# Gathers of 127, 126, 125, 124 and 120 rows by POOL, and 18 single rows by SP, in the last group of each round of a message-passing layer

## The chip, the cores and the metric

The kernel runs on one core of one Trainium2 chip. The metric is the device time of one execution in microseconds (us). Engines in this text: TensorE (PE; its weight loads are PEld), VectorE (DVE), ScalarE (ACT), GpSimd (POOL) and SyncE (SP).

## What is computed

One layer of a graph network on 6250 nodes with 4 x 64 features each and 200000 edges, sorted by their receiving node. Per edge, a small network of three silu layers turns 16 radial numbers into four weights per channel (`tpw`). They are multiplied with the sender's projected features and with four angular numbers, and summed over the receiver's edges. Then come a polynomial per node, a norm over all nodes, the residual and a layer norm. Cut to what matters here:

```python
up0 = h0 @ W_up0;  up1 = einsum('ncx,cd->ndx', h1, W_up1)      # once per node
tpw = (silu(silu(silu(rbf @ M1) @ M2) @ M3) @ M4).reshape(-1, 4, C)
x0 = up0[snd];  x1 = up1[snd]                                  # the gather: one row of 256 floats per edge
m0e = tpw[:, 0] * x0 * sh0[:, None] + tpw[:, 3] * einsum('ecx,ex->ec', x1, sh1) * inv3
m1e = tpw[:, 1][:, :, None] * x0[:, :, None] * sh1[:, None, :] + tpw[:, 2][:, :, None] * x1 * sh0[:, None, None]
msg0 = segment_sum(m0e, rcv);  msg1 = segment_sum(m1e, rcv)
# per node: W_lin, polynomial, WB, Wsc; then norms over the nodes, residual, layer norm
```

## The kernel before

**Stages.** A first stage projects the nodes and writes the rows `up_rows` (each 256 floats, 1 KB) to HBM. The second, `edges_near`, is nearly the whole time. A last stage, `finish`, does the norms and the output.

**Tiling of the edges.** A tile is 128 edges, one on each partition. A group is `TG` = 8 tiles, 1024 edges; there are 196 groups. A round is `SLOTS` = 4 groups; there are 49 rounds. Group g = 4 i + u uses slot u of four buffers each for the indices (`idx[u]`), the angular numbers (`sh[u]`), the radial numbers (`rbf[u]`) and the gathered rows (`X[u]`).

**Who does what for a group.** Each engine has its own queue of instructions, and the engines meet by semaphores written out by hand.

- SP (L430 to L435) waits until the products of group g - 4 are done (`prod_done`), then issues three loads for group g (`load_edges`, L173 to L175). Each adds to `loaded[u]`.
- POOL (L443 to L452) waits for `loaded[u]` and for the products of group g - 4, and issues eight indirect DMAs (L449), one per tile, each fetching 128 rows of `up_rows` to `X[u][:, t, :]` by the indices in `idx[u][:, t:t + 1]`. Each adds 16 to `gathered[u]`.
- TensorE (L524) does, in one step, the hidden layers of group g + 1 (L465, L470, L475), the last layer `tpw` of group g (L488), the sums of group g - 1 (L506, L509) and the shift to nodes of group g - 2 (L520). L465 waits for `loaded` of group g + 1. Because this step of TensorE runs while VectorE is at the products of group g - 1, L465 wants the load of a group about two groups ahead of the products.
- ScalarE does the silu and copies the strips (L573, L578).
- VectorE (L649) adds the sums of group g - 2 to the nodes (L647, at an address that it reads from SBUF into a register at L643), then multiplies `tpw` with the gathered rows, four times L633 and twice L637 (`products`, L627), then makes the marks for the next group (L623, L612, L616). The first product of a group waits for all eight gathers, `gathered[u]` (L630).
- From the second half on, one node tile per round is worked off between these (`node...`), with pieces of VectorE work inside the groups u = 1, 2 and 3.

All engines run the same order: two rounds written out, a loop, one round, a loop, and the last round (`run_steps`, L80).

Of the kernel before, what the change touches and what calls it, by code (L numbers as in the profile page):

```python
# [12 lines left out]
P = 128  # L13
# [3 lines left out]
TG = 8  # L17
GE = TG * P
SLOTS = 4
BANKS = 4  # L20
STRIP = P // BANKS
NEAR = 24
REACH = 88
OWN_DOTS = 2
EPS = 1e-5

# [30 lines left out]
def first_tile(bank):  # L58

    return 4 * (bank % 2) + 2 * (bank // 2)  # L60
# [7 lines left out]
def at_least(engine, semaphore, value):  # L68

    if isinstance(value, int) and value <= 0:  # L70
        return
    engine.wait_ge(semaphore, value)

def clear(engine, passed):

    engine.sem_inc(passed, 1)

def run_steps(engine, step, sz, extra):  # L80

    last = sz.rounds - 1
    for g in range(2 * SLOTS):
        step(g // SLOTS, g % SLOTS, None)
    with engine.Fori(2, sz.node_from) as i:
        for u in range(SLOTS):
            step(i, u, None)
    for u in range(SLOTS):
        step(sz.node_from, u, 0)  # L90
    with engine.Fori(sz.node_from + 1, last) as i:
        for u in range(SLOTS):
            step(i, u, i - sz.node_from)
    for u in range(SLOTS):
        step(last, u, last - sz.node_from)
    for g in range(sz.groups, sz.groups + extra):
        step(g // SLOTS, g % SLOTS, None)
# [26 lines left out]
def slot_of(i, u, ahead=0):  # L124

    return i + (u + ahead) // SLOTS, (u + ahead) % SLOTS

def build(nc, x_cm, src_idx, dst_pt, dst_rows, first_dst, sh_in, rbf_in, w_up_dram, table_dram, out, sz):

    G = sz.groups
    with ExitStack() as top:
# [45 lines left out]
        with ExitStack() as ctx:  # L178
# [90 lines left out]
            def _(dve):  # L269
                nc.vector.memset(ones[:, :], 1.0)  # L270
                nc.vector.memset(eps_col[:, :], EPS).then_inc(dve_step, 1)

# [103 lines left out]
def edges_near(nc, block, sz, up_dram, load_edges, idx, sh, rbf, loaded, parts, lane_row, rel, strip_at, base_i,  # L376
               misfit, sums, node):

    G = sz.groups
    w_m1, w_m2, w_m3, w_m4 = parts["w_m1"], parts["w_m2"], parts["w_m3"], parts["w_m4"]  # L380
    with ExitStack() as ctx:
        def sb(name, shape, dt=F32):
            return ctx.enter_context(nc.sbuf_tensor("near_" + name, shape, dt))
# [4 lines left out]
        def sem(name):  # L388
            return ctx.enter_context(nc.semaphore("near_" + name))

        X = [sb(f"X{s}", [P, TG, F]) for s in range(SLOTS)]
# [23 lines left out]
        prod_done = sem("prod_done")  # L416
        marked, hot_done = sem("marked"), sem("hot_done")
        summed, strips_out = sem("summed"), sem("strips_out")
        shift_done, shifted, added = sem("shift_done"), sem("shifted"), sem("added")
        gathers_cleared = sem("gathers_cleared")  # L420

        n_in = 3

# [4 lines left out]
        @block.sync  # L428
        def _(sp):
            def step(i, u, k):  # L430
                g = SLOTS * i + u
                if isinstance(g, int) and g < SLOTS:
                    return
                at_least(sp, prod_done, BANKS * (g - SLOTS + 1))
                load_edges(sp, g, u)  # L435

            with chosen(sp):
                run_steps(sp, step, sz, 0)
                sp.wait_ge(added, G)

        @block.gpsimd
        def _(pool):
            def step(i, u, k):  # L443
                g = SLOTS * i + u
                pool.wait_ge(loaded[u], 16 * n_in * (i + 1))
                at_least(pool, prod_done, BANKS * (g - SLOTS + 1))
                clear(pool, gathers_cleared)
                for t in range(TG):
                    pool.indirect_dma_start(  # L449
                        out=X[u][:, t, :], out_offset=None, in_=up_dram[:, :],  # L450
                        in_offset=bass.IndirectOffsetOnAxis(ap=idx[u][:, t:t + 1], axis=0),
                    ).then_inc(gathered[u], 16)  # L452

            with chosen(pool):
                run_steps(pool, step, sz, 0)
# [149 lines left out]
        @block.vector  # L605
        def _(dve):
            def make_hot(g, i, u):

                dve.wait_ge(loaded[u], 16 * n_in * (i + 1))
                at_least(dve, hot_done, g)  # L610
                at_least(dve, summed, g - 1)
                nc.vector.tensor_tensor(marks, lanes[:, 0:NEAR].unsqueeze(1).to_broadcast([P, TG, NEAR]),  # L612
                                        rel[:, bass.ds(g * TG, TG)].unsqueeze(2).to_broadcast([P, TG, NEAR]),
                                        ALU.is_equal).then_inc(marked, 1)
                dve.wait_ge(marked, g + 1)
                nc.vector.tensor_tensor(hot[u % 2][:, :, :, :],  # L616
                                        marks.unsqueeze(2).to_broadcast([P, TG, 4, NEAR]),
                                        sh[u][:, :, :].unsqueeze(3).to_broadcast([P, TG, 4, NEAR]),
                                        ALU.mult).then_inc(hot_done, 1)

            def make_shift(g, u):
                at_least(dve, shifted, g - 1)
                nc.vector.tensor_tensor(shift[u % 2][:, :], lanes,  # L623
                                        strip_at[:, bass.ds(g, 1)].to_broadcast([P, REACH]),
                                        ALU.is_equal).then_inc(shift_done, 1)

            def products(g, i, u, b):  # L627
                t = slice(first_tile(b), first_tile(b) + 2)
                if b == 0:
                    dve.wait_ge(gathered[u], 16 * TG * (i + 1))  # L630
                    at_least(dve, summed, g - 1)
                dve.wait_ge(mm4, BANKS * g + b + 1)
                nc.vector.tensor_tensor(prod[u % 2][:, t, 0::7, :], tpw_ps[b][:, :, 0::3, :],  # L633
                                        X[u][:, t, 0:C].unsqueeze(2).to_broadcast([P, 2, 2, C]), ALU.mult)
                x1 = X[u][:, t, C:F].rearrange("p t (k c) -> p t k c", k=3)
                for n in range(2):
                    done = nc.vector.tensor_tensor(prod[u % 2][:, t, 1 + 3 * n:4 + 3 * n, :],  # L637
                                                   tpw_ps[b][:, :, 1 + n:2 + n, :].to_broadcast([P, 2, 3, C]),
                                                   x1, ALU.mult)
                done.then_inc(prod_done, 1)  # L640

            def add_nodes(g):
                first = dve.value_load(base_i[0:1, bass.ds(g, 1)], min_val=0, max_val=sz.rows - REACH)  # L643
                here = sums[:, :, bass.ds(first, REACH)]
                dve.wait_ge(shifted, g + 1)
                at_least(dve, added, g)
                nc.vector.tensor_tensor(here, node_ps, here, ALU.add).then_inc(added, 1)  # L647

            def step(i, u, k):  # L649
                g = SLOTS * i + u  # L650
                static = isinstance(g, int)
                here = not (static and g >= G)
                ni, nu = slot_of(i, u, 1)
                if not (static and g < 2):
                    add_nodes(g - 2)
                if k is not None and u == 3:
                    node.contract(dve, k, 0, acc, 8)
                if here:
                    for b in range(BANKS):
                        products(g, i, u, b)  # L660
                        if k is not None and u in (1, 2):
                            node.contract(dve, k, 0, acc, BANKS * (u - 1) + b)
                    make_shift(g, u)
                if k is not None and u == 0 and not (static and k == 0):
                    node.add_up(dve, k - 1)
                if not (static and g + 1 >= G):
                    make_hot(g + 1, ni, nu)

            with chosen(dve):
                nc.vector.memset(sum_ps[:, :], 0.0)  # L670
                nc.vector.tensor_copy(lanes, lane_row[:, 0:REACH]).then_inc(ready, 1)
                dve.wait_ge(ready, 1)
                make_hot(0, 0, 0)
                run_steps(dve, step, sz, 2)
                node.add_up(dve, sz.early - 1)
                for k in range(sz.early, sz.tiles):
                    for part in range(9):
                        node.contract(dve, k, k % 2, acc, part)
                for k in range(sz.early, sz.tiles):
                    node.add_up(dve, k)  # L680

def edges_any(nc, block, sz, up_dram, sums_dram, dst_pt, dst_rows, load_edges, idx, sh, rbf, loaded, parts,
# [7 lines left out]
    with ExitStack() as ctx:  # L691
# [196 lines left out]
        def _(act):  # L888
# [19 lines left out]
            def dot_products(i, u, tiles):  # L908

                g = SLOTS * i + u  # L910
                if isinstance(g, int) and g < OWN_DOTS:
                    return
# [67 lines left out]
        def _(dve):  # L980
# [34 lines left out]
            def sum_first(g, u):  # L1015

                if isinstance(g, int) and g < OWN_DOTS:

# [7 lines left out]
                else:  # L1026
                    dve.wait_ge(dots_done, g - OWN_DOTS + 1)
                nc.vector.tensor_tensor(dot01[:, :, :], dots[u % 2][:, :, 0, :], dots[u % 2][:, :, 1, :],
# [524 lines left out]
```

## Time and profile before

| | us |
|---|---|
| two runs | 2115.21, 2121.63 |
| their median | 2118.42 |
| the profiled execution | 2116.3 |
| its span, first to last instruction | 2114.4 |
| mean granted TensorE clock | 0.961 |

| engine | busy, us | share of the span |
|---|---|---|
| PE | 1836.5 | 87% |
| DVE | 1491.8 | 71% |
| POOL | 1494.4 | 71% |
| PEld | 1019.2 | 48% |
| ACT | 536.5 | 25% |

A row of the costliest groups reads: line, engine, operation, what is written from what, how many, then busy time in us and mean ns of one, then how long its engine was idle just before such instructions, and what ended most of that. "issue" is idle time for which the profile shows nothing waited for. The busy share is a mean over the whole; what bounds the kernel is read from waits.

### The profile page before, as it was taken

To read this page: it belongs to the slowest core of one execution; us is meant where nothing else is said; L and a number is where in the kernel's file an instruction comes from. 1 tells how busy PE (TensorE), PEld (TensorE's weight loads), DVE (VectorE), ACT (ScalarE), POOL (GpSimd) and SP (SyncE) were. 2 spreads that over 40 slices of the span, in tenths; PEclk is the share of its full clock that TensorE was granted. 3 is DMA by queue.
4 is the path that set the end of the run, shared out by engine and by line. 5 is a ranking of instruction groups with operands and counts; after the bars stand their busy time and mean duration, and the time that the engine had idled before them with its cause. 6 is when DMAs were issued, how large, how long until landed. Compare 5 with 4: busy or idle time off the path is not lost. (4 is left out here: it accounts for less than half of the span.)

```text
span 2114.4 us, 52302 instructions
## 1 busy us (share of the span) xinstructions
PE 1836.5 (87%) x18546; PEld 1019.2 (48%) x18546; DVE 1491.8 (71%) x3645; ACT 536.5 (25%) x1056; POOL 1494.4 (71%) x1577
## 2 busy tenths in 40 slices
PE   5988898888888888888889999999999999999945
PEld 5444444444444444444445555455555555555533
DVE  4567666666666666666667777777777777777748
ACT  2222222222222222222222222222222222222227
POOL 2777777777777777777777777777777777777700
PEclk8899999999999999999999999999999999999975
DMA  8343333333333334334333433433343333333313
GB/s 299 108 115 113 114 114 113 114 113 114 112 114 113 114 114 113 114 113 114 114 113 114 116 114 113 114 114 114 112 115 114 113 114 114 114 114 113 111 16 124
DMA packets 161824, 245.13 MB, mean 116 GB/s; under 512 B 85360, under 2 KB 104944, under 8 KB 161776
## 3 DMA queue, kind: packets, MB, share of 16 engines
q0 software_dynamic: 75264, 205.62, 33.2%
q1 hardware_dynamic: 79904, 32.36, 5.8%
q10 hardware_dynamic: 6608, 6.55, 0.9%
q8 instruction: 24, 0.39, 0.1%
q14 instruction: 24, 0.20, 0.0%
HBM read 231.29 MB, written 13.11 MB: 116 GB/s over the span
## 5 line engine op out<-in xcount | busy, mean ns | idle before, releaser
L449 POOL DMA_INDIRECT near_X<-up_rows,idx x1568 | 1482.7, 946 | 518.6 <-issue 515.5
L637 DVE TENSOR_TENSOR near_prod<-near_tpw_ps,near_X 128x384 f32<-128x384 f32 x1568 | 794.0, 548 | 0.0
L633 DVE TENSOR_TENSOR near_prod<-near_tpw_ps,near_X 128x256 f32<-128x256 f32 x784 | 327.8, 418 | 530.5 <-DMA near_X<-up_rows,idx 515.2
L573 ACT ACTIVATE near_hid<-near_hid_ps 128x512 f32<-128x512 f32 x588 | 351.1, 597 | 1085.4 <-PE near_hid_ps L475 572.7
L488 PE MATMUL near_tpw_ps<-table,near_hid 64*128 64x256 f32 x3136 | 451.9, 407 | 0.0
L506 PE MATMUL near_sum_ps<-near_prod,near_hot 128*24 128x256 f32 x3136 | 250.6, 391 | 203.8 <-DVE sums L647 203.8
L488 PEld LDWEIGHTS near_tpw_ps<-table,near_hid 64*128 64x128 f32 x3136 | 274.7, 189 | 195.6 <-issue 153.7
L509 PE MATMUL near_sum_ps<-near_prod,near_hot 128*24 128x128 f32 x9408 | 339.3, 277 | 0.0
L509 PEld LDWEIGHTS near_sum_ps<-near_prod,near_hot 128*24 128x24 f32 x9408 | 278.5, 105 | 69.1 <-issue 2.4
L506 PEld LDWEIGHTS near_sum_ps<-near_prod,near_hot 128*24 128x24 f32 x3136 | 61.0, 101 | 422.2 <-issue 400.4
L475 PE MATMUL near_hid_ps<-near_hid,table 128*128 128x512 f32 x392 | 234.4, 682 | 1.4 <-ACT near_hid L573 1.4
L465 PE MATMUL near_hid_ps<-rbf,table 32*128 32x512 f32 x392 | 221.5, 645 | 6.9 <-issue 6.1
L470 PE MATMUL near_hid_ps<-near_hid,table 128*128 128x512 f32 x392 | 222.5, 650 | 0.7 <-ACT near_hid L573 0.7
L616 DVE TENSOR_TENSOR near_hot<-near_mark_ps,sh 128x768 f32<-128x768 f32 x196 | 187.7, 957 | 6.8
L520 PEld LDWEIGHTS near_sum_ps<-near_shift,near_strips 128*128 128x128 f32 x784 | 102.3, 190 | 148.3 <-ACT near_strips L578 113.9
L578 ACT ACTIVATE near_strips<-near_sum_ps 128x256 f32<-128x256 f32 x196 | 75.1, 383 | 345.0 <-PE near_sum_ps L509 321.5
L520 PE MATMUL near_sum_ps<-near_shift,near_strips 128*128 128x88 f32 x784 | 132.9, 292 | 1.0 <-ACT near_strips L578 1.0
L470 PEld LDWEIGHTS near_hid_ps<-near_hid,table 128*128 128x128 f32 x392 | 58.8, 189 | 67.1 <-issue 64.5
L647 DVE TENSOR_TENSOR sums<-near_sum_ps,sums 128x176 f32 x196 | 66.9, 342 | 26.3 <-issue 18.2
L475 PEld LDWEIGHTS near_hid_ps<-near_hid,table 128*128 128x128 f32 x392 | 61.5, 198 | 46.5 <-issue 42.0
L465 PEld LDWEIGHTS near_hid_ps<-rbf,table 32*128 32x128 f32 x392 | 57.8, 184 | 54.3 <-issue 51.5
L612 DVE TENSOR_TENSOR near_mark_ps<-near_mark_ps,rel 128x192 f32<-128x192 f32 x196 | 70.0, 357 | 0.0
(128 smaller groups left out, 693.7 us busy)
## 6 DMA issues: line engine op xcount, KB each, us to landing
near_X<-up_rows,idx POOLq DMA_INDIRECT x1568
rbf<-rbf_in_dram SPq DMA_DIRECT2D x196, 64.0 KB
x<-x_cm_dram SPq DMA_DIRECT2D x12, 512.0 KB, 11.0
up_rows<-up_sb ACTq DMA_DIRECT2D x12, 512.0 KB, 4.9
out_dram<-fin_y SPq DMA_DIRECT2D x12, 512.0 KB, 2.9
idx<-src_idx_dram SPq DMA_DIRECT2D x196, 4.0 KB
sh<-sh_in_dram SPq DMA_DIRECT2D x196, 16.0 KB
table<-table_dram SPq DMA_DIRECT2D x1, 998.0 KB, 9.7
```

The source lines that it names most:

```text
L449: pool.indirect_dma_start(out=X[u][:, t, :], out_offset=None, in_=up_dram[:, :], in_offset=bass.IndirectOffsetOnAxis(ap=idx[u][:, t:t + 1] ...
L465: nc.tensor.matmul(hid_ps[:, :], w_m1[rows, :], rbf[u], start=True, stop=True).then_inc(mm1, 1)
L470: nc.tensor.matmul(hid_ps[:, :], w_m2[:, :], hid[:, :], start=True, stop=True).then_inc(mm2, 1)
L475: nc.tensor.matmul(hid_ps[:, :], w_m3[:, :], hid[:, :], start=True, stop=True).then_inc(mm3, 1)
L488: done = nc.tensor.matmul(tpw_ps[2 * r + h][:, k, :, :], hid3[u % 2][rows, q * P:(q + 1) * P], w_m4[rows, h * F:(h + 1) * F], start=True, ...
L506: done = nc.tensor.matmul(strip_ps[rows, :, :], hot[u % 2][:, t, 0, :], prod[u % 2][:, t, 0:4, :], start=k == 0, stop=False)
L509: done = nc.tensor.matmul(strip_ps[rows, 0:c + 1:c, :], hot[u % 2][:, t, c, :], prod[u % 2][:, t, 3 + c:8:4 - c, :], start=False, stop=k = ...
L520: done = nc.tensor.matmul(node_ps[:, b, :], strips[u % 2][:, b * P:(b + 1) * P], shift[u % 2][:, :], start=True, stop=True)
L573: nc.scalar.activation(out[:, :], hid_ps[:, :], ACT.Silu).then_inc((act1, act2, act3)[layer], 1)
L616: nc.vector.tensor_tensor(hot[u % 2][:, :, :, :], marks.unsqueeze(2).to_broadcast([P, TG, 4, NEAR]), sh[u][:, :, :].unsqueeze(3).to_broadc ...
L633: nc.vector.tensor_tensor(prod[u % 2][:, t, 0::7, :], tpw_ps[b][:, :, 0::3, :], X[u][:, t, 0:C].unsqueeze(2).to_broadcast([P, 2, 2, C]), A ...
L637: done = nc.vector.tensor_tensor(prod[u % 2][:, t, 1 + 3 * n:4 + 3 * n, :], tpw_ps[b][:, :, 1 + n:2 + n, :].to_broadcast([P, 2, 3, C]), x1 ...
```

## The change

In the group u = 3 of each round, POOL gathers fewer rows of the tiles 0 to 4: 127, 126, 125, 124 and 120. The tiles 5 to 7, and all tiles of the other groups, are gathered with 128 rows as before. The other 1 + 2 + 3 + 4 + 8 = 18 rows, those of the last partitions, are fetched by SP: for each it reads the index from SBUF into a register (with a bounds test) and issues a DMA of one row of 1 KB with that register as the address. All 18 add to one semaphore, `by_hand`, for which VectorE waits before the products of such a group.

SP does the 18 fetches of a round right after its loads for the group u = 0 of the next round, so behind the wait for the products of the group u = 0 of the same round, and ahead of its loads for the next u = 1. SP's order is run one step longer, for the last round.

```diff
+BY_HAND = (1, 2, 3, 4, 8, 0, 0, 0)
...
+        by_hand, fetches_cleared = sem("by_hand"), sem("fetches_cleared")
...
             def step(i, u, k):
                 g = SLOTS * i + u
-                if isinstance(g, int) and g < SLOTS:
-                    return
-                at_least(sp, prod_done, BANKS * (g - SLOTS + 1))
-                load_edges(sp, g, u)
+                static = isinstance(g, int)
+                if not (static and not SLOTS <= g < G):
+                    at_least(sp, prod_done, BANKS * (g - SLOTS + 1))
+                    load_edges(sp, g, u)
+                if u == 0 and not (static and g == 0):
+                    fetch_rows(*slot_of(i, u, -1))
+
+            def fetch_rows(i, u):
+
+                sp.wait_ge(loaded[u], 16 * n_in * (i + 1))
+                at_least(sp, prod_done, BANKS * (SLOTS * i + u - SLOTS + 1))
+                clear(sp, fetches_cleared)
+                for t in range(TG):
+                    for p in range(P - BY_HAND[t], P):
+                        row = sp.value_load(idx[u][p:p + 1, t:t + 1], min_val=0, max_val=sz.rows - 1)
+                        sp.dma_start(X[u][p:p + 1, t, :], up_dram[bass.ds(row, 1), :]).then_inc(by_hand, 16)
 
             with chosen(sp):
-                run_steps(sp, step, sz, 0)
+                run_steps(sp, step, sz, 1)
                 sp.wait_ge(added, G)
...
                 for t in range(TG):
+                    some = P - BY_HAND[t] if u == SLOTS - 1 else P
                     pool.indirect_dma_start(
-                        out=X[u][:, t, :], out_offset=None, in_=up_dram[:, :],
-                        in_offset=bass.IndirectOffsetOnAxis(ap=idx[u][:, t:t + 1], axis=0),
+                        out=X[u][0:some, t, :], out_offset=None, in_=up_dram[:, :],
+                        in_offset=bass.IndirectOffsetOnAxis(ap=idx[u][0:some, t:t + 1], axis=0),
                     ).then_inc(gathered[u], 16)
...
                 if b == 0:
                     dve.wait_ge(gathered[u], 16 * TG * (i + 1))
+                    if u == SLOTS - 1:
+                        dve.wait_ge(by_hand, 16 * sum(BY_HAND) * (i + 1))
                     at_least(dve, summed, g - 1)
```

## Rows read from the trace of the kernel before

**Rows 1.** The page: span, and busy time of each engine.
```profile
span 2114.4 us, 52302 instructions
PE 1836.5 (87%) x18546; PEld 1019.2 (48%) x18546; DVE 1491.8 (71%) x3645; ACT 536.5 (25%) x1056; POOL 1494.4 (71%) x1577
```

**Rows 2.** The page's costliest groups: the gathers.
```profile
L449 POOL DMA_INDIRECT near_X<-up_rows,idx x1568 | 1482.7, 946 | 518.6 <-issue 515.5
```

**Rows 3.** Waits: who waited for whom, us in total, times, longest.
```profile
DVE near_prod L633 <- DMA near_X<-up_rows,idx: 515.2, 194, 4.5
...
POOL near_X L449 <- DVE near_prod L637: 3.0, 10, 0.3
...
SPq L173 <- DVE near_prod L637: 1599.1, 192, 22.1
```

**Rows 4.** Timeline of POOL (start, us, instruction): first, some middle, last gathers.
```profile
53.75 1.11 POOL L449 DMA_INDIRECT near_X<-up_rows,idx  x1 [41.20 <-issue]
...
1002.77 0.95 POOL L449 DMA_INDIRECT near_X<-up_rows,idx  x1 [0.30 <-issue]
...
2012.89 0.94 POOL L449 DMA_INDIRECT near_X<-up_rows,idx  x1 [0.30 <-issue]
```

**Rows 5.** DMA queue of the gathers: packets, MB, share of 16 engines.
```profile
q0 software_dynamic: 75264, 205.62, 33.2%
```

**Rows 6.** Stretches from a gather's start on; last: clock, DMA share, GB/s.
```profile
1002.77:1002.97 0.20, 0.20 (x8) 0.14 (x4) 0.00 (x0) 0.00 (x0) 0.20 (x1) 1.00 0.17 43
1002.97:1003.17 0.20, 0.20 (x13) 0.18 (x8) 0.00 (x0) 0.00 (x0) 0.20 (x1) 1.00 0.40 73
1003.17:1003.37 0.20, 0.20 (x19) 0.20 (x12) 0.00 (x0) 0.00 (x0) 0.20 (x1) 1.00 1.08 201
```

**Rows 7.** Timeline of POOL at the start: a small instruction.
```profile
1.26 0.12 POOL L241 IOTA lane_col_i<- 128x1 int32 x1
```

**Rows 8.** Timeline around three groups, and one start with node work.
```profile
1001.18 0.96 DVE L616 TENSOR_TENSOR near_hot<-near_mark_ps,sh 128x768 f32<-128x768 f32 x1
1001.43 0.33 SPq L174 DMA_DIRECT2D rbf<-rbf_in_dram  x1
1001.95 0.33 SPq L175 DMA_DIRECT2D sh<-sh_in_dram  x1
1002.07 0.34 DVE L647 TENSOR_TENSOR sums<-near_sum_ps,sums 128x176 f32 x1
1005.65 0.42 DVE L633 TENSOR_TENSOR near_prod<-near_tpw_ps,near_X 128x256 f32<-128x256 f32 x1 [3.24 <-DMA near_X<-up_rows,idx]
1007.11 1.12 PE L465 MATMUL near_hid_ps<-rbf,table 32*128 32x512 f32 x2
1009.78 1.01 DVE L637 TENSOR_TENSOR near_prod<-near_tpw_ps,near_X 128x384 f32<-128x384 f32 x2
1012.17 0.34 SPq L175 DMA_DIRECT2D sh<-sh_in_dram  x1
1035.70 0.43 DVE L633 TENSOR_TENSOR near_prod<-near_tpw_ps,near_X 128x256 f32<-128x256 f32 x1 [3.17 <-DMA near_X<-up_rows,idx]
...
1965.70 0.42 DVE L633 TENSOR_TENSOR near_prod<-near_tpw_ps,near_X 128x256 f32<-128x256 f32 x1 [1.36 <-DMA near_X<-up_rows,idx]
```

**Rows 9.** Lines 643, 425 and 174: duration ns min/median/max, first and last start.
```profile
L643 DVEq FUSED_REGOPS  x241: 46/190/190, 82.3 to 2021.6; - x121
L643 DVEq TENSOR_LOAD <-base_i x196: 300/306/324, 81.9 to 2021.3; - x196
L643 DVEq SEQ_ASSERT  x196: 23/23/39, 82.5 to 2021.8; - x196
...
L425 SPq TENSOR_LOAD <-misfit x1: 465/465/465, 52.0 to 52.0; - x1
...
L174 SPq DMA_DIRECT2D rbf<-rbf_in_dram x196: 331/331/573, 28.3 to 1981.3; - x196
L174 SPq FUSED_REGOPS  x180: 46/51/51, 111.1 to 1941.4; - x180
L174 SPq MOVE rbf<-rbf_in_dram x180: 29/29/29, 111.2 to 1941.5; - x180
```

**Rows 10.** The page's DMA issues: KB each, median us from issue to landing.
```profile
w_up<-w_up_dram SPq DMA_DIRECT2D x1, 128.0 KB, 2.1
```

## The prediction

> **What bounds the kernel now.** I read the page's span and its costliest groups first [rows 1, 2]. TensorE is busy for 1836.5 us of 2114.4, POOL for only 1494.4, so the busy shares alone would name the wrong engine. The waits say more [rows 3]: in 194 of the 196 groups VectorE's first product (L633) waits for the gathered rows, 515.2 us in all, and POOL itself waits for somebody else only 10 times, 3.0 us in all. The timeline of POOL settles it [rows 4]: 1568 gathers run from 53.75 to 2012.89, so one starts every (2012.89 - 53.75) / 1567 = 1.250 us, of which 0.946 us is the instruction and 0.30 us a gap that ends with no wait. A group of eight takes 10.0 us, a round of four groups 40.0 us, and 49 rounds 1960 us. What lies around that is 53.75 us ahead of the first gather and 101.5 us after the start of the last. Every microsecond added to POOL's stream or taken out of it is therefore a microsecond of the whole; everything else in the loop has slack. VectorE sits idle about 3.2 us ahead of a group's products, 1.36 us in the rounds that carry node work [rows 8]. SP spends most of its time in a wait (1599.1 us) [rows 3].
>
> The sum is made against the profiled execution's own 2116.3 us. The median of the two runs shown, 2118.4, is 0.1% above it.
>
> **Part 1, POOL's gathers.** In the group with u = 3 five gathers of 128 rows become gathers of 127, 126, 125, 124 and 120. No gather goes away: POOL still issues 1568. The trace has no gather of any other size than 128 rows, so the price of the five must be bounded.
>
> If a gather's time went strictly by its rows, one row would be 946 / 128 = 7.4 ns [rows 2], and 18 rows less would save 0.133 us a round, 6.5 us over 49 rounds: 2110. If its time were all fixed, nothing: 2116. Those are the two ends of "rows alone".
>
 [...]
>
> What is a step worth? At most what eight of them leave of a gather. The smallest POOL instruction here, an iota over one column, takes 0.124 us, 0.12 in its row [rows 7], and the table of stretches shows the DMA engines' share jumping from 0.17 and 0.40 to 1.08 at 0.4 us after the gather's start [rows 6]. If all steps were done by then, a step is (0.40 - 0.12) / 8 = 35 ns; if they filled the whole instruction it would be (0.946 - 0.12) / 8 = 103 ns, which I take to be an outer bound (160 x 0.103 = 16.5 us a round, 808 us in all, 2924). At the low end a step costs no more than the 7.4 ns that a row has now. Between 7.4 and 35 ns, ends five times apart, I take the geometric middle, 16 ns, because the early transfers put the steps into the first part of the instruction. That is 160 x 16 ns = 2.6 us a round and 49 x 2.6 = 126 us. The ends give 58 and 274 us.
>
> **What a long share does to the transfers.** The mean time of a row on its DMA engine is 0.332 x 16 x 2114.4 us / (1568 x 128) = 56 ns [rows 5]. 127 rows on one engine are 7.1 us. The gather of 127 is the first of its group, and the last starts at least 8.75 us later, so its rows land before the group's last ones; the later shares on that engine can push the end of the group by about 1 us (127 + 7 x 8 rows = 10.2 us against 10.0), at worst 3 us if the shares of 25 and 31 rows fall on the same engine. VectorE's idle time of 1.4 to 3.2 us hides it, and if it doesn't, POOL still doesn't notice: it reuses a slot only four groups later. Priced at nothing except once at the end of the last round, under 3 us.
>
> **Part 2, SP's fetches.** SP gets 18 times a register read, its bounds test and a DMA. From the same operations elsewhere [rows 9]: read 0.306 (DVE's L643), register arithmetic 0.190, assert 0.023, then address arithmetic 0.051, move 0.029 and the DMA issue 0.331 us: 0.93. The two issues at 1001.43 and 1001.95 are 0.52 apart for 0.41 of instructions [rows 8], a gap of 0.04 per instruction, so six of them add 0.22. One fetch is 1.15 us, 18 are 20.7 us. From above: all of VectorE's same register read fits between the starts of L616 and L647, 1001.18 to 1002.07, 0.89 us; with 0.52 for the DMA that is 1.41 us a fetch.
>
> Now the clock of a round, counted from the start of the products of group u = 0. The products end 5.1 us later (1005.65 to 10.79), and SP has then issued the next idx, rbf and sh by 12.51, 6.9 us after the start [rows 8]. The fetches end at 6.9 + 20.7 = 27.6, their rows land about 2.1 us later (the nearest known landing [rows 10]), at 29.7. The products of u = 3 start three groups on, at 1035.70 - 1005.65 = 30.05. It fits by 0.3 us. Queued behind the fetches on SP is the load of the group after the next: issued by 29.2, landed by 31.3, and the first who wants it is TensorE's L465, 1.46 us after the start of those products, at 31.5. Fits by 0.2. Moved past SP's queue, POOL's own need of these indices comes only at 40. So the fetches cost nothing, hidden under the other three groups' gathers, but with hardly any cover left: lateness of up to about 2 us is still taken up by VectorE's idle time, which puts the point from which it decides at (30.05 + 2 - 6.9 - 2.1) / 18 = 1.28 us a fetch. The DMAs add 18 KB to the round's 4 MB. The wait on by_hand and the semaphore clears are a few tens of ns on engines with slack.
>
> **The sum.** 2116.3 + 126 (POOL's extra steps) + 0 (SP, hidden) = 2242 us.
>
> **The rivals.** *Rows alone:* shares may be unequal, or steps are almost free; 2110 to 2117, faster than my forecast by all of its term and no longer measurable. For it speaks that POOL's time may be mostly fixed; against it that 128 rows in 946 ns with something fixed besides is too quick for one row after another, so rows are surely handled 16 abreast. *SP's queue decides:* a fetch takes over 1.28 us. Then SP, the products of u = 3, those of u = 0 and SP again form a closed chain, and each 0.1 us per fetch adds 1.8 us a round. At 1.4 us it is 0.12 x 18 x 49 = 106 us, 2222; it passes 2% from 1.33. Against it stand the shorter reads above, for it SP's own single read of 0.465 us [rows 9], taken while five engines read at once. [...] *Faster:* what a gather costs is not its steps but what it does per DMA engine. Then (0.946 - 0.12) / 16 = 52 ns an engine, 39 engines instead of 80 in five gathers, 41 x 52 ns = 2.1 us a round less, 105 us: 2011. It decides from 17 engines' worth of saving a round (0.86 us), and nothing in the trace speaks for it but that the packet count goes by engines.
>
> **How the numbers follow.** More steps on POOL 0.47; rows alone 0.37; SP's queue 0.09; faster 0.07. My forecast is the likeliest, 2242, with its own range of 2174 to 2390. The measurement tells about 2% (42 us) from no change. Slower is then 0.47 + 0.09 = 0.56, same 0.37, faster 0.07. The range leaves out the faster case (0.07) and steps above 35 ns (0.12), and so runs from 2105 to 2395.
>
> **What would show it.** In the profile after, L449 has its 1568 gathers with a maximum far above 1.1 us: the gather of 127 rows at 0.946 + 119 x 0.016 = 2.9 us, that of 124 at 1.3, that of 120 unchanged. If the longest stays at 0.95, the step on shares is wrong and the time is 2110 to 2117. If 127 rows take less than 128, the rival "faster" is right. On SP the issues of the fetch line stand 1.15 us apart; from 1.3 on the wait ahead of L633 in the last group of a round grows and POOL begins to wait for L637. Fewer than 48 packets for some gathers on q0, or more, would show how the shares fell. I am wrong above all if a gather of 127 rows is handled like one of 128.

## The result and the profile after

The changed kernel takes 2237.69 us (two runs, 2235.24 and 2240.14) against 2118.42 before: ratio 1.0551, 95% interval 1.053 to 1.0571. It is 119 us slower. These are the lines of the page after, with its span, busy times and the row of the gathers (now L465), answering to [rows 1, 2]:

```profile
span 2233.5 us, 57782 instructions
PE 1917.7 (86%) x18546; PEld 1053.0 (47%) x18546; DVE 1494.7 (67%) x3645; ACT 537.1 (24%) x1056; POOL 1613.5 (72%) x1577
...
L465 POOL DMA_INDIRECT near_X<-up_rows,idx x1568 | 1601.7, 1022 | 518.0 <-issue 509.1
```

The profiled execution took 2235.24 us, 118.9 more than before's 2116.3. POOL is busy with the same 1568 gathers for 1601.7 instead of 1482.7 us, 119.0 more, and its idle time ahead of them is the same, 518.0 against 518.6. The loss is inside the gathers: 115.7 us of it in the eight of each group u = 3, 3.3 us in the 1176 others. (TensorE is busy 81 us longer with the same 18546 matmuls, at a mean granted clock of 0.922 instead of 0.961.) The waits, answering to [rows 3]:

```profile
DVE near_prod L651 <- DMA near_X<-up_rows,idx: 524.4, 179, 6.1
...
PE near_hid_ps L481 <- DMA sh<-sh_in_dram: 68.7, 30, 5.2
DVE near_prod L651 <- DMA near_X<-up_rows: 65.6, 11, 7.6
...
POOL near_X L465 <- DMA sh<-sh_in_dram: 7.3, 24, 0.3
```

The third row is the wait for SP's fetches: it ends VectorE's idle time 11 times in 196, and the round shown next is one of the 11. TensorE waits 30 times for a load that stood behind the fetches on SP, and POOL only in passing, never over 0.3 us. Now POOL's timeline over the last group of one round, with the gathers around it, answering to [rows 4], and the first product of the group:

```profile
1015.35 0.95 POOL L465 DMA_INDIRECT near_X<-up_rows,idx  x1 [0.31 <-issue]
1016.60 2.56 POOL L465 DMA_INDIRECT near_X<-up_rows,idx  x1 [0.30 <-issue]
1019.46 0.99 POOL L465 DMA_INDIRECT near_X<-up_rows,idx  x1 [0.30 <-issue]
1020.75 1.20 POOL L465 DMA_INDIRECT near_X<-up_rows,idx  x1 [0.30 <-issue]
1022.26 1.30 POOL L465 DMA_INDIRECT near_X<-up_rows,idx  x1 [0.30 <-issue]
1023.87 0.99 POOL L465 DMA_INDIRECT near_X<-up_rows,idx  x1 [0.30 <-issue]
1025.16 0.99 POOL L465 DMA_INDIRECT near_X<-up_rows,idx  x1 [0.30 <-issue]
1026.46 0.96 POOL L465 DMA_INDIRECT near_X<-up_rows,idx  x1 [0.30 <-issue]
1027.72 0.94 POOL L465 DMA_INDIRECT near_X<-up_rows,idx  x1 [0.30 <-issue]
...
1030.95 0.42 DVE L651 TENSOR_TENSOR near_prod<-near_tpw_ps,near_X 128x256 f32<-128x256 f32 x1 [5.93 <-DMA near_X<-up_rows]
```

The gathers of 127, 126, 125, 124 and 120 rows take 2.56, 0.99, 1.20, 1.30 and 0.99 us. The one with one row less takes 2.7 times as long as before, the one with eight rows less hardly more than before, and the two gathers of 128 rows behind them are still a trace slower. Over the 0.95 us of the others that is 1.61 + 0.04 + 0.25 + 0.35 + 0.04 + 0.04 + 0.01 = 2.34 us a round, 115 us in 49 rounds. The gaps are 0.30 us as before.

Is POOL at work in that time, or do the DMA engines hold it up? A row of the next view is a stretch (start, end, length), the busy time of PE, PEld, DVE, ACT and POOL in it, then the granted clock, the busy share of the DMA engines and GB/s. The first three rows are of the kernel before, around its very first gather (53.75 to 54.86), the last two are in the gather of 127 rows:

```profile
53.75:54.86 1.11, 1.11 (x2) 0.00 (x0) 1.04 (x3) 0.39 (x1) 1.11 (x1) 0.50 0.02 7
54.86:55.41 0.55, 0.31 (x1) 0.00 (x0) 0.32 (x1) 0.20 (x1) 0.25 (x1) 0.50 0.00 0
55.41:55.81 0.40, 0.00 (x0) 0.00 (x0) 0.00 (x0) 0.40 (x1) 0.40 (x1) 0.50 0.62 143
...
1017.00:1017.88 0.88, 0.88 (x2) 0.13 (x2) 0.00 (x0) 0.00 (x0) 0.88 (x1) 1.00 0.51 150
1017.88:1019.16 1.28, 1.28 (x13) 0.83 (x16) 0.96 (x3) 0.60 (x1) 1.28 (x1) 1.00 0.00 1
```

The rows of a gather start to move only after POOL is done with it: the first packets of q0 start 0.70 us after the end of the first gather. The transfers from 1017.00 to 1017.88 therefore belong to the gather before, which ended at 1016.30. In the last 1.28 us of the long gather the DMA engines have nothing to do, so POOL isn't waiting for them.

SP's fetches, answering to [rows 9], and the timeline of SP around them:

```profile
L449 SPq TENSOR_LOAD <-idx x882: 441/504/1250, 74.9 to 2121.2; - x177
L449 SPq FUSED_REGOPS  x882: 147/152/163, 75.4 to 2121.7; - x177
...
L450 SPq DMA_DIRECT2D near_X<-up_rows x882: 208/255/303, 75.8 to 2122.1; - x177
```

```profile
1006.22 0.33 SPq L177 DMA_DIRECT2D sh<-sh_in_dram  x1
1007.73 22.03 SPq L450 DMA_DIRECT2D near_X<-up_rows  x18
1030.05 0.36 SPq L175 DMA_DIRECT2D idx<-src_idx_dram  x1
```

Eighteen issues from 1007.73 to 1029.76 are (22.03 - 0.26) / 17 = 1.28 us a fetch: the register read takes 0.504 us, not VectorE's 0.306. The last row lands 1.2 us after its issue (1029.76 to 1030.95).

The queue of the gathers, answering to [rows 5], says how the shares fell:

```profile
q0 software_dynamic: 108192, 205.22, 33.2%
```

It is 108192 - 75264 = 32928 packets more for fewer bytes, 672 in each of 49 rounds.

### The profile page after: what moved, and what is told of

The parts are those of the page before. It is cut to its first block and busy times, and to the rows that moved or that the text cites. A ratio compares the mean times of both kernels' runs of the same rounds, so it can differ in the third digit from the quotient of the medians.

```text
span 2233.5 us, 57782 instructions
## 1 busy us (share of the span) xinstructions
PE 1917.7 (86%) x18546; PEld 1053.0 (47%) x18546; DVE 1494.7 (67%) x3645; ACT 537.1 (24%) x1056; POOL 1613.5 (72%) x1577
## 3 DMA queue, kind: packets, MB, share of 16 engines
q0 software_dynamic: 108192, 205.22, 33.2%
## 5 line engine op out<-in xcount | busy, mean ns | idle before, releaser
L465 POOL DMA_INDIRECT near_X<-up_rows,idx x1568 | 1601.7, 1022 | 518.0 <-issue 509.1
L504 PE MATMUL near_tpw_ps<-table,near_hid 64*128 64x256 f32 x3136 | 476.0, 422 | 0.0
L522 PE MATMUL near_sum_ps<-near_prod,near_hot 128*24 128x256 f32 x3136 | 257.7, 401 | 174.5 <-DVE sums L665 174.2
L504 PEld LDWEIGHTS near_tpw_ps<-table,near_hid 64*128 64x128 f32 x3136 | 287.5, 197 | 206.0 <-issue 136.2
L525 PE MATMUL near_sum_ps<-near_prod,near_hot 128*24 128x128 f32 x9408 | 346.6, 281 | 0.0
L525 PEld LDWEIGHTS near_sum_ps<-near_prod,near_hot 128*24 128x24 f32 x9408 | 284.8, 106 | 74.4 <-issue 9.7
L481 PE MATMUL near_hid_ps<-rbf,table 32*128 32x512 f32 x392 | 230.0, 667 | 75.2 <-DMA sh<-sh_in_dram 68.7
L522 PEld LDWEIGHTS near_sum_ps<-near_prod,near_hot 128*24 128x24 f32 x3136 | 61.4, 102 | 406.9 <-issue 387.7
L491 PE MATMUL near_hid_ps<-near_hid,table 128*128 128x512 f32 x392 | 241.8, 701 | 1.4 <-ACT near_hid L589 1.4
L486 PE MATMUL near_hid_ps<-near_hid,table 128*128 128x512 f32 x392 | 240.1, 697 | 0.7 <-ACT near_hid L589 0.7
L536 PE MATMUL near_sum_ps<-near_shift,near_strips 128*128 128x88 f32 x784 | 139.7, 303 | 1.0 <-ACT near_strips L594 1.0
L486 PEld LDWEIGHTS near_hid_ps<-near_hid,table 128*128 128x128 f32 x392 | 63.1, 203 | 73.9 <-issue 71.3
L491 PEld LDWEIGHTS near_hid_ps<-near_hid,table 128*128 128x128 f32 x392 | 63.5, 204 | 48.4 <-issue 43.8
```

The costliest lines, as they stand in the source:

```text
L465: pool.indirect_dma_start(out=X[u][0:some, t, :], out_offset=None, in_=up_dram[:, :], in_offset=bass.IndirectOffsetOnAxis(ap=idx[u][0:some ...
L481: nc.tensor.matmul(hid_ps[:, :], w_m1[rows, :], rbf[u], start=True, stop=True).then_inc(mm1, 1)
L486: nc.tensor.matmul(hid_ps[:, :], w_m2[:, :], hid[:, :], start=True, stop=True).then_inc(mm2, 1)
L491: nc.tensor.matmul(hid_ps[:, :], w_m3[:, :], hid[:, :], start=True, stop=True).then_inc(mm3, 1)
L504: done = nc.tensor.matmul(tpw_ps[2 * r + h][:, k, :, :], hid3[u % 2][rows, q * P:(q + 1) * P], w_m4[rows, h * F:(h + 1) * F], start=True, ...
L522: done = nc.tensor.matmul(strip_ps[rows, :, :], hot[u % 2][:, t, 0, :], prod[u % 2][:, t, 0:4, :], start=k == 0, stop=False)
```

## The experiments

**Gathers without fetches.** The calls of `fetch_rows` and VectorE's wait for `by_hand` go away. In the written-out first round all gathers are whole; from then on the 18 rows stay those of the round before.

```diff
-                if u == 0 and not (static and g == 0):
-                    fetch_rows(*slot_of(i, u, -1))
...
-                    if u == SLOTS - 1:
-                        dve.wait_ge(by_hand, 16 * sum(BY_HAND) * (i + 1))
...
-                    some = P - BY_HAND[t] if u == SLOTS - 1 else P
+                    some = P - BY_HAND[t] if u == SLOTS - 1 and not (isinstance(g, int) and g < SLOTS) else P
```

> The smaller gathers without SP's fetches and without VectorE's wait for them, from the second round on (the 18 rows stay those of the round before, so part of the input is not read). Theory 'steps': POOL's extra time is all there is; 48 rounds of 2.35 us more, 2118 + 113 = 2231 us, with the gather of 127 rows at 2.56 us again. Rival 'SP's queue': the fetches made the time; without them 2118 us.

Measured: 2234.46 us against 2120.91, ratio 1.0538 (1.052 to 1.0555). That is 113.6 us for 48 rounds, 2.37 a round. Its queue q0 has 107520 packets, 32256 more than before, again 672 for each of its 48 rounds. One round in its timeline: the last gather of an ordinary group, the gather of 127 rows, the ordinary group's first product, then the last gather and the first product of the group with the short gathers:

```profile
462.74 0.95 POOL L463 DMA_INDIRECT near_X<-up_rows,idx  x1 [0.30 <-issue]
463.99 2.57 POOL L463 DMA_INDIRECT near_X<-up_rows,idx  x1 [0.30 <-issue]
465.62 0.42 DVE L647 TENSOR_TENSOR near_prod<-near_tpw_ps,near_X 128x256 f32<-128x256 f32 x1 [2.71 <-DMA near_X<-up_rows,idx]
...
475.11 0.94 POOL L463 DMA_INDIRECT near_X<-up_rows,idx  x1 [0.30 <-issue]
...
477.96 0.42 DVE L647 TENSOR_TENSOR near_prod<-near_tpw_ps,near_X 128x256 f32<-128x256 f32 x1 [5.45 <-DMA near_X<-up_rows,idx]
```

So the gathers alone make the loss; *SP's queue* as its cause has fallen. The rows of both groups are there 1.9 us after the end of their last gather (463.69 to 465.62, 476.05 to 477.96). Over all rounds the medians are 1.95 us in the groups with short gathers and 1.94 in those of u = 0: here the long share on one DMA engine delays nothing.

**Fetches without short gathers.** POOL gathers 128 rows everywhere; SP reads, tests and issues as in the change, but the DMA brings half a row into a buffer that nobody reads any more.

```diff
+                        n = sum(BY_HAND[:t]) + P - 1 - p
-                        sp.dma_start(X[u][p:p + 1, t, :], up_dram[bass.ds(row, 1), :]).then_inc(by_hand, 16)
+                        sp.dma_start(lane_row[n:n + 1, :], up_dram[bass.ds(row, 1), 0:P]).then_inc(by_hand, 16)
...
-                    some = P - BY_HAND[t] if u == SLOTS - 1 else P
+                    some = P
```

> All gathers at 128 rows, and SP still does its 18 register reads and 18 DMAs a round, for which VectorE waits; the rows (half of each, 512 bytes) go to a buffer that nobody reads. Theory 'steps': POOL is back at 0.946 us a gather, the time is 2118 us plus what SP's queue now costs without the longer round as cover: at 1.28 us a fetch the last lands about 1.8 us after the gathered rows, which VectorE's idle time takes up, 2118 to 2140 us. Rival 'SP's queue': most of the 119 us stays, over 2200 us.

Measured: 2140.99 us, ratio 1.0083 (1.0057 to 1.0108), 20.1 us more than its before of 2120.91 and 1 us above the 2118 to 2140 that *steps* allowed. The waits of this kernel:

```profile
DVE near_prod L652 <- DMA lane_row<-up_rows: 253.0, 48, 7.9
...
PE near_hid_ps L482 <- DMA sh<-sh_in_dram: 113.5, 30, 5.3
...
POOL near_X L466 <- DVE near_prod L656: 29.1, 35, 2.3
```

Here the fetches end VectorE's wait 48 times instead of 11, TensorE waits longer for the delayed load, and POOL begins to wait for a free slot. In a round of 40 us eighteen fetches do not quite fit. Three products of one round and the next show it; the first and the last are the first products of u = 3, 41.0 us apart:

```profile
426.59 0.42 DVE L652 TENSOR_TENSOR near_prod<-near_tpw_ps,near_X 128x256 f32<-128x256 f32 x1 [7.09 <-DMA lane_row<-up_rows]
...
439.42 0.42 DVE L652 TENSOR_TENSOR near_prod<-near_tpw_ps,near_X 128x256 f32<-128x256 f32 x1 [2.94 <-PE near_tpw_ps L505]
...
467.59 0.42 DVE L652 TENSOR_TENSOR near_prod<-near_tpw_ps,near_X 128x256 f32<-128x256 f32 x1 [7.21 <-DMA lane_row<-up_rows]
```

This is the closed chain of the prediction's rival: late fetches make the products of u = 3 late (426.59) and hold back the load that TensorE needs, the products of u = 0 then wait for TensorE (439.42), and SP may begin the next fetches only behind those. The first 26 rounds last 40.8 us each (median) and lose nearly everything; from the 30th on it is 40.1, and why the chain lets go there is not tested. The fetches cost 20 us alone, and next to nothing in the changed kernel, where POOL's round is 2.4 us longer (42.4 us, more than the chain's 40.8): 119.3 us for both together, against 113.6 (48 rounds) and 20.1 each by itself. The two losses cover each other instead of adding.

**An even share.** The change with `BY_HAND` set so that one gather has 112 rows, seven for each DMA engine, and SP fetches the other 16.

```diff
-BY_HAND = (1, 2, 3, 4, 8, 0, 0, 0)
+BY_HAND = (16, 0, 0, 0, 0, 0, 0, 0)
```

> The same kind of change with an even share: one gather of 112 rows a round, 7 for each of 16 DMA engines, and SP fetches the other 16. Theory 'steps of 16 rows': the gather of 112 has one step less, 0.93 us, so 2117 us, and the fetches, two fewer, are hidden: 2115 to 2122 us. Rival 'any gather short of 128 rows costs': over 2160 us. Rival 'rows alone' (7.4 ns each): 0.83 us for this gather, 2112 us.

Measured: 2120.55 us against 2120.91, ratio 0.9998 (0.9988 to 1.0007). This gather takes 0.93 us, the next one 0.96, and q0 has 75264 packets as before, now with 784 of 3 KB, 16 a round, as the last three rows of 16 shares of seven would make them. Nearly as many rows moved to SP as in the change, without the loss: what costs is a count that 16 doesn't divide. It also brackets SP's limit: 16 fetches are hidden in a round of 40 us, 18 are not.

**127 rows alone.**

```diff
-BY_HAND = (1, 2, 3, 4, 8, 0, 0, 0)
+BY_HAND = (1, 0, 0, 0, 0, 0, 0, 0)
```

> Only the gather of 127 rows is left of the change, with one fetch by SP. Theory 'steps': 1.61 us more a round, 2118 + 79 = 2197 us, two thirds of the whole loss. Rival 'SP's queue': one fetch costs nothing, 2118 us.

Measured: 2201.23 us against 2120.91, ratio 1.0381 (1.0363 to 1.0398), 80.3 us more: 1.64 us in each of 49 rounds, against 1.61 from the instruction and 0.01 from the one behind it. Its packets are the cleanest evidence of how a gather is shared out:

```profile
q0 software_dynamic: 98784, 205.94, 33.2%
```

98784 - 75264 = 23520 = 49 x 480. One gather of 127 rows makes 528 packets instead of 48. Its 127 rows are 32 packets of up to four rows on one engine; 480 more are 15 x 32, and the last 16 are one for each engine at the end. The sizes of the packets in the trace agree: 49 x 15 x 31 = 22785 of 16 bytes and 49 x 15 = 735 of 12 bytes, beside 31 of 4 KB and one of 3 KB per gather, and 16 of 4 bytes in every gather, 25088 in all. So the fifteen engines that get no row seem to get as many packets as the one that has them all, with next to no bytes in them. (The trace doesn't name the engine of a packet; this is read from counts and sizes.)

**Other even sizes.** No fetches; the rest of the rows is left out, from the second round on.

```diff
-BY_HAND = (1, 2, 3, 4, 8, 0, 0, 0)
+BY_HAND = (16, 32, 64, 96, 112, 0, 0, 0)
```

> No fetches by SP; in the last group of each round but the first POOL gathers 112, 96, 64, 32 and 16 rows of the tiles 0 to 4 (the rest of the rows is left out). All divide by 16: 7, 6, 4, 2 and 1 steps. Theory 'steps' at 13.2 ns: 0.93, 0.92, 0.89, 0.87 and 0.85 us, so a gather is nearly all fixed time and 2118 - 48 x 0.26 = 2105 us. Rival 'rows alone' at 7.4 ns: 0.83, 0.71, 0.47, 0.24 and 0.12 us.

Measured: 2103.63 us against 2116.11, ratio 0.9939 (0.9916 to 0.9961). POOL's timeline, gathers of 112, 96, 64, 32 and 16 rows between two of 128:

```profile
1036.60 0.95 POOL L463 DMA_INDIRECT near_X<-up_rows,idx  x1 [0.30 <-issue]
1037.86 0.94 POOL L463 DMA_INDIRECT near_X<-up_rows,idx  x1 [0.30 <-issue]
1039.10 0.92 POOL L463 DMA_INDIRECT near_X<-up_rows,idx  x1 [0.30 <-issue]
1040.33 0.91 POOL L463 DMA_INDIRECT near_X<-up_rows,idx  x1 [0.31 <-issue]
1041.54 0.87 POOL L463 DMA_INDIRECT near_X<-up_rows,idx  x1 [0.30 <-issue]
1042.72 0.86 POOL L463 DMA_INDIRECT near_X<-up_rows,idx  x1 [0.30 <-issue]
1043.88 0.95 POOL L463 DMA_INDIRECT near_X<-up_rows,idx  x1 [0.30 <-issue]
```

A gather of an eighth of the rows takes 0.86 instead of 0.95 us. From 7 steps to 1 it falls by 0.08 us, 13 ns a step; about 0.85 us is fixed. (The gather behind the one of 16 rows takes 0.95 us.)

**Other uneven sizes.** The same with 122, 123, 119, 121 and 117 rows.

```diff
-BY_HAND = (1, 2, 3, 4, 8, 0, 0, 0)
+BY_HAND = (6, 5, 9, 7, 11, 0, 0, 0)
```

> No fetches by SP; in the last group of each round but the first POOL gathers 122, 123, 119, 121 and 117 rows of the tiles 0 to 4 (the rest is left out). The largest divisors up to 16 are 2, 3, 7, 11 and 13, so 61, 41, 17, 11 and 9 steps. Theory 'steps' at 13.2 ns over eight, and 39 ns once for a count that is not a multiple of 16 (both read from the changed kernel): 1.69, 1.42, 1.11, 1.03 and 1.00 us. Rival 'unequal shares are made evenly' would put all five at 0.95 to 0.99 us; rival 'remainders cost by what is left over from 16' would order them 122 < 123 < 119 or the other way, not by the divisor.

Measured: 2187.67 us against 2116.11, ratio 1.0339 (1.0304 to 1.0374). POOL's timeline:

```profile
1036.59 1.67 POOL L463 DMA_INDIRECT near_X<-up_rows,idx  x1 [0.30 <-issue]
1038.57 1.41 POOL L463 DMA_INDIRECT near_X<-up_rows,idx  x1 [0.30 <-issue]
1040.29 1.09 POOL L463 DMA_INDIRECT near_X<-up_rows,idx  x1 [0.30 <-issue]
1041.68 1.00 POOL L463 DMA_INDIRECT near_X<-up_rows,idx  x1 [0.30 <-issue]
1042.98 0.98 POOL L463 DMA_INDIRECT near_X<-up_rows,idx  x1 [0.30 <-issue]
```

The order goes by the largest divisor up to 16, not by the count: 122 rows (2 engines, 61 steps) 1.67, 123 (3, 41) 1.41, 119 (7, 17) 1.09, 121 (11, 11) 1.00, 117 (13, 9) 0.98. From 61 to 41 steps it is 13 ns a step, from 41 to 17 also 13. The expected five were 1.69, 1.42, 1.11, 1.03 and 1.00. What POOL does in a step can't be seen in the trace; shown is that its time grows by 13 ns with each row of the share.

All packets follow one count. If s is the share in rows, a gather makes 16 packets for each four rows of s, rounded up, and 16 at the end. The change has s = 127, 9, 25, 31 and 8, so 32 + 3 + 7 + 8 + 2 = 52 where five gathers of 128 have 10: 42 x 16 = 672, as measured. The last kernel has 16 + 11 + 5 + 3 + 3 = 38, so 28 x 16 = 448 more a round, and its q0 shows 96768, (96768 - 75264) / 48 = 448. The even sizes have 2 + 2 + 1 + 1 + 1 = 7, 48 packets fewer a round, and 72960 on q0 is (75264 - 72960) / 48 = 48 fewer.

**Whole gathers left out.** If a gather is nearly all fixed time, rows saved are worth next to nothing and gathers saved are worth 1.25 us each. The last group holds 320 real edges, so tiles 3 to 7 are padding.

```diff
+        real = -(-(sz.edges - (G - 1) * GE) // P)
+
+        def tiles_of(g):
+            return real if isinstance(g, int) and g == G - 1 else TG
...
-                for t in range(TG):
+                for t in range(tiles_of(g)):
...
-                    dve.wait_ge(gathered[u], 16 * TG * (i + 1))
+                    dve.wait_ge(gathered[u], 16 * (TG * i + tiles_of(g)))
```

> The kernel before, with whole gathers left out instead of rows: the last group has only 320 real edges, so its tiles 3 to 7 hold padding alone, and POOL doesn't gather them (their factors are zero, and the buffer holds finite rows of an earlier group). Theory 'a gather is nearly all fixed time': five gathers fewer end POOL's stream 6.3 us earlier, and the identical rows of the padding, which landed 4.4 us after the last gather instead of 1.9, go away. Of these 8.8 us VectorE and TensorE, who still have the group before to finish, give back perhaps half: 2112 to 2116 us against 2118 to 2121. Rival: the end is held by the other engines altogether, no change.

Measured: 2115.28 us against 2119.69, ratio 0.9979 (0.997 to 0.9988), 4.4 us faster than the kernel before. The timeline of its end:

```profile
2009.16 0.94 POOL L453 DMA_INDIRECT near_X<-up_rows,idx  x1 [0.30 <-issue]
...
2016.18 0.42 DVE L637 TENSOR_TENSOR near_prod<-near_tpw_ps,near_X 128x256 f32<-128x256 f32 x1
2017.45 0.41 DVE L637 TENSOR_TENSOR near_prod<-near_tpw_ps,near_X 128x256 f32<-128x256 f32 x1
2019.87 0.42 DVE L637 TENSOR_TENSOR near_prod<-near_tpw_ps,near_X 128x256 f32<-128x256 f32 x1 [1.09 <-PE near_tpw_ps L492]
```

The last group's products follow those of the group before without waiting for rows: the first starts 7.0 us after the start of the group's third gather, against 11.6 us in the kernel before, and their second half then waits 1.1 us for TensorE. So the rest of the expected 8.8 us goes to VectorE's work for the group before and to TensorE. This version is faster than both kernels, than the one before by 0.2%.

## Why the prediction was right, and where its terms were off

- **POOL's stream sets the time.** Right, and shown: 119.0 us more in POOL's gathers against 118.9 more in the profiled execution, with VectorE, TensorE and SP on slack.
- **Equal shares, 200 steps for 40.** This was the step that no row proved. The durations by divisor and the packet counts of six kernels bear it out, and 112 rows cost nothing where 127 cost 80 us. So do the sizes of q0's packets. Before there are 50176 of 4 KB and 25088 of 4 bytes, 32 and 16 a gather: two of four rows and a small one for each of 16 engines, as I had read it (what the small one is for, no run shows). The changed kernel has 931 of 1 KB and 245 of 3 KB, 19 and 5 a round, one for the rows that packets of four leave over in each share: 14 + 5 engines with 9 and 25 rows, 1 + 4 with 127 and 31. The kernel with 122, 123, 119, 121 and 117 rows has 1200 and 528, 25 and 11 in each of 48 rounds: 2 + 3 + 7 + 13 engines with 61, 41, 17 and 9 rows, and 11 with 11. Each time it is the largest divisor up to 16.
- **The price of a step.** I took 16 ns; it is 13. My term of 126 us for 160 steps should have been 160 x 0.013 x 49 = 102 us. I forecast 127 rows at 2.9 us and 120 rows "unchanged"; they take 2.56 and 0.99. What filled the gap is a term I left out: a count that 16 doesn't divide costs something besides its steps (0.04 us for 120 rows, which have the eight steps of 128), and the two whole gathers behind are slower by 0.04 and 0.01 us. Together that is 2.34 - 2.08 = 0.26 us a round, 13 us. The last 4 us of the 119 are nearly all in gathers that the change doesn't touch. The forecast of 2242 is near 2237.7 because errors of opposite sign nearly met.
- **The bounds of that price.** My upper bound of 35 ns was a wrong reading. I took the rise of the DMA engines' share 0.4 us after a gather's start for that gather's own transfers; they are those of the gather before, which had ended at 1002.47, 0.70 us ahead of the rise at 1003.17, as in the stretches shown above. So nothing put the steps into the first part of the instruction, and the only bound from above was the outer one, 103 ns. The same geometric middle of 7.4 and 103 would have been 28 ns, 215 us of loss. That I took 16 where 13 is true was luck.
- **The long share hides.** Right: in the kernel without fetches such a group's rows are there 1.9 us after its last gather, like those of any other group. With 127 rows alone, where the group ends 0.7 us sooner, it is 2.35 us (median) against 1.94; the kernel with 112 rows has 2.24 as well, so at most a part of this is the long share, and VectorE's idle time takes it up.
- **A fetch costs 1.15 us.** This term was mis-sized: it costs 1.28. I took the register read from VectorE's 196 of 0.306 us, although a row of SP's own stood beside it, 0.465; measured 0.504 in the changed kernel. The row of the same engine was the nearer one, few as it was. The DMA issue was overpriced in turn, 0.255 instead of 0.331.
- **Hidden, with 0.3 us to spare.** Right for the changed kernel by its result, wrong in its reason. Put the measured numbers into the clock of the round: the fetches are issued by 6.9 + 18 x 1.28 = 29.9 and the last row lands 1.2 us later (I had 2.1), at 31.1 instead of 29.7. That is 1 us past the 30.05 of a 40 us round, and the experiment in such a round loses 20 us. What kept it hidden is POOL's longer round, which I had not put into this clock: in the changed kernel the products of u = 3 start about 32.7 us after those of u = 0.
- **The rivals.** *Rows alone* fell (0.133 us a round saved at best, and 127 rows take 2.56 us). *SP's queue* is real: it costs 20 us where POOL's round is 40 us, and at most about 3 us in the changed kernel. *Faster* fell: 127 rows on one engine take 2.56 us, 128 on sixteen 0.95.

## What to carry to other kernels

Give an indirect gather a number of rows that 16 divides. Here the gathers of 128, 112, 96, 64, 32 and 16 rows took 0.86 to 0.95 us, those of the ten other counts 0.98 to 2.56. With 127 rows (of 1 KB here) it costs 2.7 times a gather of 128, so a gather padded to 128 rows (0.95 us) beats one of 127 (2.56 us). Such a gather of 128 rows is nearly all fixed time, 0.85 of 0.95 us and a gap of 0.30 besides, so save gathers, not rows. And when two losses sit on engines that wait for each other, measure each alone: here 114 and 20 us made 119.

## What the hardware showed that I had not expected

- Engines without a share are not left out. By the counts and sizes on q0 each gets as many nearly empty packets as a share has: 480, of 16 or 12 bytes, for a gather of 127 rows.
- A gather's packets begin to move only about 0.7 us after POOL has finished the instruction (0.69 to 0.71 us behind the first gather of every kernel here), also where it takes 2.56 us: there the next packet of q0 starts 0.65 us after its end (median of 49).
- Some gathers of fewer rows than 128 leave something behind: the whole gathers after them took 0.99 and 0.96 instead of 0.95 us in the changed kernel, and 0.96 after the gather of 112 rows, but 0.95 after the one of 16. I have no explanation that a run tests.
- A register read from SBUF took SP 0.504 us and VectorE 0.306 us (medians over 882 and 196).
- The 128-row gather takes 0.946 us in some executions and 0.949 in others, the unchanged sizes included. Over 1568 gathers this is 5 us of spread, which hides what is left of the fetches' cost in the changed kernel. Whether they cost it 0 or 3 us stays open.
